# First stage of a fused vision tower: less VectorE work before the feed-forward, one mixed weight split later, one maximum in a wait

**Profiler page.** How to read it: one execution, slowest core, us unless ns; L and a number is a source line. 1 busy time by engine, 2 the same in 40 slices (tenths; PEclk the granted TensorE clock), 3 DMA queues, 4 the chain that set the end, 5 groups by cost and what they waited for, 6 DMA issues and landing times.

```text
span 236.8 us, 4972 instructions
## 1 busy us (share of the span) xinstructions
PE 206.9 (87%) x1967; PEld 133.3 (56%) x1967; DVE 194.3 (82%) x440; ACT 142.7 (60%) x226; POOL 55.6 (23%) x88
## 2 busy tenths in 40 slices
PE   8999989899999998899999895977779505999995
PEld 4998434436565897664789463522435203444885
DVE  0498999998698796859978899999898896888962
ACT  4115677536337979449543887989864295259630
POOL 7011300060011032130012304537560101330800
PEclk9999999999999999999999999999999965699999
DMA  6999600200000000000000000000000000000013
GB/s 210 376 411 236 186 0 8 94 0 1 3 3 0 3 4 0 3 0 3 0 3 0 1 3 0 6 0 3 0 0 3 0 0 3 1 0 0 3 33 102
DMA packets 4811, 10.07 MB, mean 43 GB/s; under 512 B 857, under 2 KB 2457, under 8 KB 4788
## 3 DMA queue, kind: packets, MB, share of 16 engines
q1 hardware_dynamic: 4644, 9.74, 12.7%
q10 hardware_dynamic: 144, 0.01, 0.0%
HBM read 8.96 MB, written 0.79 MB: 41 GB/s over the span
## 4 chain that ended last, share of the span: by engine, by line
PE 52%; DVE 31%; ACT 10%; issue 4%; POOL 1%; DVEq 0%; POOLq 0%; ACTq 0%
PE bank L1591 10%; PE bank L1580 9%; PE bank L1526 4%; DVE hh L962 3%; DVE amc L1337 3%; PE bank L1569 3%; PE bank L1888 2%; DVE hh L1395 2%; PE bank L1647 2%; PE bank L1620 2%; PE bank L1533 2%; PE bank L1684 2%; PE bank L1559 2%; PE bank L1706 2%; ACT x_sb L790 2%
## 5 line engine op out<-in xcount | busy, mean ns | idle before, releaser
L1580 PE MATMUL bank<-xt,ff_hl 128*128 128x512 f16 x120 | 27.5, 379 | 1.1 <-ACT xt L551 0.6
L1526 PE MATMUL bank<-ff_hl,eye 128*128 128x512 f16 (+1 forms) x95 | 25.4, 391 | 0.0
L570 ACT ACTIVATE pt<-bank,cols_sb,pw 128x512 f32<-128x512 f32 x24 | 17.9, 772 | 10.6 <-PE bank L1580 10.6
L1580 PEld LDWEIGHTS bank<-xt,ff_hl 128*128 128x128 f16 x120 | 11.4, 98 | 14.7 <-ACT xt L546 1.0
L962 DVE SCALAR_TENSOR_TENSOR hh<-pt,pw,hh 128x512 f16<-128x512 f32 x24 | 17.0, 747 | 0.3
L1647 PE MATMUL bank<-wp_sb,x_sb 128*128 128x192 f32 x96 | 17.1, 340 | 0.0
L1647 PEld LDWEIGHTS bank<-wp_sb,x_sb 128*128 128x128 f32 x96 | 16.7, 201 | 0.6 <-issue 0.3
L1559 PE MATMUL bank<-const_sb,amc 128*128 128x128 f32 x19 | 4.8, 307 | 14.0 <-DVE amc L1441 9.0
L454 POOL TENSOR_SCALAR var_eps<-mv 128x2 f32<-128x2 f32 x12 | 2.9, 238 | 50.9 <-DVE mv L889 50.9
L1526 PEld LDWEIGHTS bank<-ff_hl,eye 128*128 128x128 f16 x95 | 9.4, 104 | 9.0 <-issue 2.5
L1580 PE MATMUL bank<-xt,fc_hl 128*128 128x512 f16 x60 | 13.6, 379 | 0.2 <-ACT xt L845 0.2
(11 more groups left out here) (283 smaller groups left out, 520.4 us busy)
## 6 DMA issues: line engine op xcount, KB each, us to landing
x_sb<-in_x SPq DMA_DIRECT2D x7, 384.0 KB, 7.9
wide_in<-in_ff_w SPq DMA_DIRECT2D x1, 768.0 KB, 7.5
wide_in<-in_w_fc SPq DMA_DIRECT2D x1, 768.0 KB, 6.0
wp_sb<-in_patch_w SPq DMA_DIRECT2D x2, 288.0 KB, 3.6
wide_out<-in_ff_w SPq DMA_DIRECT2D x1, 576.0 KB, 9.8
win_sb<-in_w_in SPq DMA_DIRECT2D x1, 576.0 KB, 12.6
wide_out<-in_w_proj SPq DMA_DIRECT2D x1, 576.0 KB, 3.7
out<-xr SPq DMA_DIRECT2D x3, 192.0 KB, 2.6
```

The costliest lines, as they stand in the source:

```text
L570: act.activation(g32[:, n % PAIRS, :], bank[:, :], ACT.Gelu_apprx_tanh, bias=bias[:, m:m + 1], scale=scale).then_inc(s["g_ready"], 1)
L1526: pe.matmul(banks[(at[0] + ahead) % BANKS][:, 0:columns], eye16[:], w2, start=True, stop=True)
L1580: ins = pe.matmul(bank[:, :], w[:, z, c, 128 * m:128 * m + 128], xt[:, k, half(h)], start=n == 0, stop=n == len(products) - 1)
```

**Timings so far.**

| What | us |
|---|---|
| Median of 3 runs (lowest, highest) | 239.19 (239.05, 240.20) |
| The profiled execution's own time | 238.64 |
| Its span | 236.8 |
| Busy TensorE matmul, VectorE, ScalarE, GpSimd | 206.9, 194.3, 142.7, 55.6 |
| One high cast of a hidden block, VectorE L972 / ScalarE L560 | 0.48 / 0.71 |
| One low part of a hidden block, VectorE L962 | 0.75 |
| One step of `bound_of_hidden`, VectorE L989, L990 | 0.21 |
| Sum of a patch duo, VectorE L982 | 0.55 |
| Patch tiles 6 and 7, TensorE L1647: end of the last matmul | at 22.07 |
| Low part of the second duo, VectorE L918: end | at 21.12 |
| Maximum of `wide_out`, VectorE L1032: end | at 33.83 |
| Last projection add of the first half's x2, VectorE L1187, start | at 93.67 |

**Computes.**

```python
# T = 16*64 = 1024 tokens, D = 192, F = 768, 12 heads
h = tok(x)      # patches -> layer norm + positions -> ff -> window attention -> + -> ff -> +
h = h + attn(layernorm(h), w_in, w_out)         # fake-quantised attention
h = h + ffn(layernorm(h), w_fc, w_proj, alphas) # mixed weights W0 = w_fc*C0, W1 = w_proj*C1

# tok, the part at the head of the kernel
x = einsum('bchpwq,dcpq->bhwd', patches, patch_w) + patch_b
x = layernorm(x) * ln_g + ln_b + positions
y = gelu(x @ ff1_w + ff1_b) @ ff2_w + ff2_b     # first feed-forward
x = sparse_attn(y) + x
x = gelu(x @ ff1_w + ff1_b) @ ff2_w + ff2_b + x # second feed-forward

def fake_quant(x):                              # attn: weights, q, k, v, scores, ...
    scale = max(max(abs(x)), 1e-8) / 127
    return clip(round(x / scale), -127, 127) * scale
```

**Patch.**

- TensorE: patch tile 7 is done after the first half is turned; the five idle-filling matmuls (`warm(5)`) are gone. `stack` takes its 16 transposes duo by duo, low columns and both-part columns in turn, and gives both banks at the end. This `stack` serves all six stages that turn an input.
- VectorE: the sum of patch duo 2 goes ahead of the second duo's low part. `bound_of_hidden` of the first feed-forward goes to GpSimd. In the first half, five of the six high casts (before, three) are ScalarE's. The copy of `xT` leaves one step earlier.
- The high and low parts of the mixed `w_proj` are taken later: ScalarE's behind the table load, VectorE's behind the first `hidden_scale`.
- The maximum of the normalised duos 2 and 3, one reduction before, is two, that of duo 3 in the wait for its high part.

```diff
@@ -80,7 +80,7 @@
     def per_pair(s, h):
         return [(s, h, g) for g in range(PAIRS)]
 
-    t = [("patch", u) for u in (0, 1)] + red("w1") + [("patch", u) for u in (2, 3)] + stack("xT", 0)
+    t = [("patch", u) for u in (0, 1)] + red("w1") + [("patch", 2)] + stack("xT", 0) + [("patch", 3)]
     t += ff1("ff1", 0)[:5] + stack("xT", 1) + ff1("ff1", 0)[5:] + ff1("ff1", 1)[:1] + red("w2") + ff1("ff1", 1)[1:]
     t += ff2(0) + qkv(0)[:2] + [("mixA", i) for i in range(4)] + red("win")
     t += qkv(0)[2:4] + [("mixB", i) for i in range(3)] + [("mixC",)] + qkv(0)[4:]
@@ -454,7 +454,11 @@
                     link(pool.tensor_scalar(var_eps[:, a], mv[:, a, 1], LN_EPS, None, ALU.add))
                     pool.tensor_tensor(rstd[:, a], var_eps[:, a], neghalf[:, a], ALU.pow).then_inc(s["rstd_ready"], 1)
 
-            layer_norm_rstd(0)
+            layer_norm_rstd(0, (0, 1))
+            pool.wait_ge(s["amax_all"], REDUCTION["w1"])
+            link(pool.tensor_scalar(pw[:, 5:6], pw[:, 7:8], amg[:, 12:13], float(D), ALU.mult, ALU.mult))
+            pool.tensor_scalar(pw[:, 5:6], pw[:, 5:6], amg[:, 13:14], None, ALU.add).then_inc(s["bound_ready"], 1)
+            layer_norm_rstd(0, (2, 3))
             pool.wait_ge(s["dma_rows_late"], 16)
             pool.wait_ge(s["mixa_ready"], 1)
             pool.wait_ge(s["x1_ready"], DUOS)
@@ -659,7 +663,7 @@
                     act.wait_ge(s["wscale_ready"], 3)
 
             act.wait_ge(s["wscale_ready"], 2)
-            gelu("ff1", 0, cols_sb, pw[:, 12:13], pw[:, 17:18], second_half, highs={4: (1,), 5: (3, 5)})
+            gelu("ff1", 0, cols_sb, pw[:, 12:13], pw[:, 17:18], second_half, highs={4: (1,), 5: (2, 3, 4, 5)})
             act.wait_ge(s["dma_ff2"], 16)
             act.wait_ge(s["wscale_ready"], 4)
             high_weights(ff2_hl, wide_out[:], pw[:, 18:19])
@@ -694,12 +698,12 @@
             copy_score(1, 2)
             copy_score(1, 5)
             exponentials(1, (3, 2, 4, 5))
-            high_weights(pj_hl, wide_out[:], pm[:, 4:5])
             transposed_out(1, range(0, 2))
             act.wait_ge(s["dma_vb"], 16 * CHUNKS)
             context_out(0)
             transposed_out(1, range(2, PAIRS))
             table(ACT.Gelu_apprx_tanh)
+            high_weights(pj_hl, wide_out[:], pm[:, 4:5])
 
             def second_high(u):
                 act.wait_ge(s["x2up_ready"], u // 2 + 1)
@@ -949,14 +953,15 @@
                     ins.then_inc(s[signal], 1)
                 link(dve.tensor_scalar(down.bitcast(I32), p, float(TOP << 23), None, ALU.subtract))
 
-            hs = [0]
-
-            def split_hidden(up, between=lambda m: None):
+            hs, theirs = [0], [0]
+
+            def split_hidden(up, between=lambda m: None, by_act=(1, 3, 5)):
 
                 def low(n, ready):
                     m, h = n % FM, n // FM % 2
-                    if m % 2:
-                        dve.wait_ge(s["hhi_ready"], (n + 1) // 2)
+                    if m in by_act:
+                        theirs[0] += 1
+                        dve.wait_ge(s["hhi_ready"], theirs[0])
                     else:
                         need(ready)
                     dve.scalar_tensor_tensor(out=hh[:, 1, m, half(h)], in0=g32[:, n % PAIRS, :], scalar=up,
@@ -967,7 +972,7 @@
                 for m in range(FM):
                     n = hs[0]
                     hs[0] += 1
-                    if m % 2 == 0:
+                    if m not in by_act:
                         dve.wait_ge(s["g_ready"], n + 1)
                         ins = dve.tensor_scalar(hh[:, 0, m, half(n // FM % 2)], g32[:, n % PAIRS, :], up, None, ALU.mult)
                         now = mark(ins)
@@ -977,12 +982,18 @@
                     ready = now
                 low(n, ready)
 
-            def patch_out(u):
+            def patch_sum(u):
                 bank = full(dve, "patch", u)
                 dve.tensor_tensor(duo(xr, u), bank[:, 0:2 * D].rearrange("p (t n) -> p t n", t=2),
                                   over(row["patch_b"], 2), ALU.add).then_inc(s["xr_ready"], 1)
+
+            def patch_stats(u):
                 dve.wait_ge(s["xr_ready"], u + 1)
                 stats_of(xr, u)
+
+            def patch_out(u):
+                patch_sum(u)
+                patch_stats(u)
 
             def bound_of_hidden(dst, bound, weight):
 
@@ -1013,21 +1024,23 @@
             powers(amg[:, 12:13], pw[:, 16:17], pw[:, 8:9], "wscale_ready")
             first_affine(1, first_centre(1))
             dve.tensor_scalar(pw[:, 12:13], pw[:, 8:9], pw[:, 11:12], None, ALU.mult).then_inc(s["wscale_ready"], 1)
+            patch_sum(2)
             first_low(1)
             low_weights(ff1_hl, wide_in[:], pw[:, 16:17], "ff1w_ready")
-            patch_out(2)
+            patch_stats(2)
             patch_out(3)
             first_affine(2, first_centre(2))
             first_affine(3, first_centre(3))
             first_low(2)
             first_low(3)
-            bound_of_hidden(pw[:, 5:6], pw[:, 7:8], amg[:, 12:13])
+            dve.wait_ge(s["bound_ready"], 1)
             powers(pw[:, 5:6], pw[:, 17:18], pw[:, 9:10], "wscale_ready")
 
             def second_weights(m):
-                if m == 1:
+                if m == 0:
                     bank = full(dve, "xT", 1, 1)
                     dve.tensor_copy(xt[:, 0, half(1)], bank[:, 0:HALF // 2].bitcast(F16)).then_inc(s["xtb_ready"], 1)
+                if m == 1:
                     dve.wait_ge(s["dma_ff2"], 16)
                     dve.tensor_reduce(amc[:, 14:15], wide_out[:], AX.XY, ALU.max,
                                       apply_absolute_value=True).then_inc(s["amax_part"], 1)
@@ -1037,7 +1050,7 @@
                     dve.tensor_scalar(pw[:, 13:14], pw[:, 10:11], pw[:, 9:10], None,
                                       ALU.mult).then_inc(s["wscale_ready"], 1)
 
-            split_hidden(pw[:, 17:18], second_weights)
+            split_hidden(pw[:, 17:18], second_weights, by_act=range(1, FM))
             low_weights(ff2_hl, wide_out[:], pw[:, 18:19], "ff2w_ready")
             split_hidden(pw[:, 17:18])
 
@@ -1215,7 +1228,6 @@
             context_out(0, 0)
             context_out(0, 1)
             low_weights(fc_hl, wide_in[:], pm[:, 3:4], "fcw_ready")
-            low_weights(pj_hl, wide_out[:], pm[:, 4:5], "fcw_ready")
             projection_out(0)
             context_out(1, 0)
             second_scale(0)
@@ -1224,6 +1236,7 @@
                 dve.wait_ge(s["x2hi_ready"], u + 1)
                 second_low(u)
             hidden_scale(0)
+            low_weights(pj_hl, wide_out[:], pm[:, 4:5], "fcw_ready")
             projection_out(1)
             second_scale(1)
             link(dve.tensor_scalar(xs_a[:, 4:6, 0, :], duo(x2, 2), pw[:, 26:27], None, ALU.mult))
@@ -1290,14 +1303,15 @@
             normal_maxima(59, 1, 1)
             low_input(2, 0)
             norm(3, DUOS, "xn_ready")
+            normal_maxima(61, 3, 1)
             low_input(3, 0)
             feature_maxima(0, 0, qr)
             feature_maxima(0, 1, kr)
             bank = full(dve, "aT", 1, 1)
             dve.tensor_copy(xt[:, 0, half(1)], bank[:, 0:HALF // 2].bitcast(F16)).then_inc(s["aT1_ready"], 1)
             value_maxima(0)
-            need(normal_maxima(60, 2, 2))
-            dve.tensor_reduce(amc[:, 5:6], amc[:, 58:61], AX.X, ALU.max).then_inc(s["xn_part"], 1)
+            need(normal_maxima(60, 2, 1))
+            dve.tensor_reduce(amc[:, 5:6], amc[:, 58:62], AX.X, ALU.max).then_inc(s["xn_part"], 1)
             value_maxima(1)
             feature_maxima(1, 0, qr)
             feature_maxima(1, 1, kr)
@@ -1532,20 +1546,23 @@
                 for _ in range(n):
                     pe.matmul(banks[at[0]][:, :], hh[:, 0, 0, 0:128], zeros, start=True, stop=True)
 
-            def stack(stage, h, xs):
-
-                bank = begin(stage, h, 0)[:, :].bitcast(F16)
-                for z in range(2):
-                    for i in range(HT):
-                        ins = pe.transpose(bank[:, HALF * z + 128 * i:HALF * z + 128 * i + 128],
-                                           xs[:, HT * h + i, z, LOW:D], eye16[:])
-                end(ins)
-                bank = begin(stage, h, 1)[:, 0:HALF // 2].bitcast(F16)
-                for i in range(HT):
+            def stack(stage, h, xs, ready=lambda u: None):
+
+                lows = begin(stage, h, 0)[:, :].bitcast(F16)
+                both = begin(stage, h, 1, ahead=1)[:, 0:HALF // 2].bitcast(F16)
+                last = {}
+                for u in range(2):
+                    ready(u)
                     for z in range(2):
-                        ins = pe.transpose(bank[LOW * z:LOW * z + LOW, 128 * i:128 * i + 128],
-                                           xs[:, HT * h + i, z, 0:LOW], eye16[:])
-                end(ins)
+                        for i in (2 * u, 2 * u + 1):
+                            last[0] = pe.transpose(lows[:, HALF * z + 128 * i:HALF * z + 128 * i + 128],
```

(20 more changed lines are left out.)

**Forecast.** Up to 50 us the prediction put the chain of waits on VectorE, with TensorE close behind. Its terms summed as -1.1 - 0.9 + 0.4 = -1.6, so 237.6 us, range 236.6 to 238.8.

**Outcome.** Change in run time: -0.74%.

| | before | after |
|---|---|---|
| Median of 9 runs each, us (lowest, highest) | 238.84 (238.50, 240.20) | 237.70 (236.92, 238.09) |
| The profiled execution's own time, us | 238.64 | 237.70 |
| Its span, us | 236.8 | 235.9 |

The ratio is 0.9926, with a 95% interval of 0.9899 to 0.9953: the change made the kernel faster, by 1.1 us in the medians. The ratio's middle would be 1.8 us and its interval 1.1 to 2.4 us, so the runs show the direction and leave the size open between these. The forecast was 237.6 us.

The account below looks back on a forecast made before the run.

Parts of the forecast that it names:

- the first stage: Up to the queries: the output copy at 45.55 us should come about 1.1 us earlier and the queries with it: -1.1.
- the late split of `w_proj`: Ahead of the projection: ScalarE copies the turned context about 0.9 us earlier and TensorE's idle 0.92 closes: -0.9.
- the new order of the transposes: Third feed-forward and first turning of the normalised input: first bank after 12 transposes, not 8; ScalarE waits: +0.4 us.
- 2.0 us of work off VectorE: First stage: VectorE loses about 0.55 us (patch sum), 0.49 (two bound steps with gaps) and 0.96 (two casts).
- ScalarE's two extra casts: First stage: at 0.71 us each they hold up some low parts, so the output copy comes about 1.1 us earlier.
- VectorE's 1.41 us low part: Ahead of the projection: the low part, forecast as 1.4 us, lands in the 1.25 us wait, costing nearly nothing.
- The moved maximum: Maximum of the normalised duos: it fills a wait, but VectorE waits for ScalarE's feature copies behind it: 0.

**Why the forecast time was right, and which of its terms were not.**

The forecast was 237.6 us as the sum of -1.1 for the first stage, -0.9 for the late split of `w_proj` and +0.4 for the new order of the transposes. The measured median was 237.70, ratio 0.9926 (0.9899 to 0.9953). The direction and both sources of gain were right. But the total is as near as it is by luck: misses in the terms offset each other, and the forecast took its 1.6 us off 239.19 us, the median of three runs, where nine runs of the kernel before gave 238.84. The medians differ by 1.14 us and the two profiled executions by 0.90, not by 1.6.

**The main cause: the shorter first stage, 1.56 us.** From the low part of the second duo to the first query product the kernel before took 26.00 us and the kernel after 24.44. With the first stage's change alone the stretch was again 24.43 us and the kernel took 237.65 us against 238.89. It takes both VectorE's lighter queue and TensorE's earlier start: with two of the five casts back on VectorE the stretch was 25.21 us, and TensorE waited 0.91 us for VectorE; with patch tile 7 and the five fill matmuls back ahead of the first feed-forward it was 24.94 us, and VectorE waited 0.25 and 0.56 us for ScalarE's high parts and got the bank of its `xT` copy 0.22 us late.

**The term was under-sized, by 0.46 us.** The forecast took 2.0 us of work off VectorE (0.55 for a patch sum, 0.49 for two bound steps, 0.96 for two casts) and then expected only 1.1 to come out, because ScalarE's two extra casts should hold up the low parts. That step failed: from the start of the hidden split to the output copy VectorE had no wait, with five casts on ScalarE or with three. What was lost came before the split. VectorE waited 0.33 us for the last patch duo, which now comes later, and lost 0.1 around it, so the split began 0.64 us earlier (30.33 against 30.97) and not 1.0. The copy of `xT`, moved between the first cast and its low part, filled 0.12 us that VectorE had between them, so the maximum of the weights ended 0.77 us earlier (33.06 against 33.83). The two casts that ScalarE took over gave the other 0.79. They are not worth 0.96: a cast's record lasts 0.48 us, but where its own low part does not follow, the next instruction starts 0.39 to 0.40 us after the cast's start. Giving two casts back cost 0.77 us. The shares of the patch sum, the bound steps and the moved copy are read from the traces; no run takes them apart.

So VectorE's output copy began at 43.99 instead of 45.55. TensorE was ready just in time: its second half waits for the spread of the weight maximum and gained the same 0.77 us, its products ended at 44.82, the copy at 44.79, and the first query product began at 44.94 (before: products to 45.59, query product at 46.50 after a wait of 0.92 for VectorE). By these times the engines are level at the output copy.

**The late split: -0.9 forecast, -0.78 measured.** ScalarE's 1.24 us cast of `w_proj` stood ahead of its copy of the turned context, for which the first projection product waits. With the split moved and nothing else, the stretch to the first projection fell from 44.30 to 43.52 us and the kernel took 237.87 us against 238.89. VectorE's 1.41 us low part in a 1.25 us wait was free, as forecast: the stretch between the two projections stayed at 9.43 us.

**The transposes: +0.4 forecast, +0.98 measured.** The new order gives the first of the two banks later. The step that failed is the size of that delay and the number of places. The forecast let the first bank come half of 0.41 us later and charged that at two turnings. In fact, at the turning ahead of the third feed-forward, the first bank's copy starts 0.98 us after the first transpose instead of 0.65, because the two kinds of transposes, now in alternating groups of four, also run slower than in groups of eight: from the first transpose to the end of the last one 1.18 us against 0.95. And it cost at four places, since the longer turning also delays TensorE where no copy is waited for: 0.17, 0.36, 0.33 and 0.12 us, which happen to add up to 0.98 too. With the old order put back behind the first stage, those stretches fell by 0.97 us in all and the kernel took 236.22 us against 238.89, ratio 0.9893 (0.9840 to 0.9946).

**The clock: not in the forecast, +0.52 in the profiled execution.** Ahead of the spread of the scores' maximum (the small matmul that gives it to all partitions) stand 23 fill matmuls in TensorE's order, whose results nobody reads. In the profiled execution of the kernel before they took 5.14 us and the spread waited only for VectorE:

```profile
150.40 5.14 PE L1526 MATMUL bank<-ff_hl,eye 128*128 128x512 f16 x23
...
155.89 0.32 PE L1559 MATMUL bank<-const_sb,amc 128*128 128x128 f32 x1 [0.35 <-DVE amc L1340]
```

In that of the kernel after, the granted clock was lower, and the windows show it (us, then busy time of PE, PEld, DVE, ACT, POOL, granted clock, DMA share, GB/s):

```profile
147.00:149.00 2.00, 1.78 (x91) 1.47 (x80) 2.00 (x2) 2.00 (x5) 2.00 (x2) 0.78 0.04 8
149.00:151.00 2.00, 2.00 (x7) 0.66 (x6) 2.00 (x3) 2.00 (x5) 0.75 (x1) 0.50 0.01 4
```

and the fill took 6.41 us, while VectorE had its maximum at 154.02:

```profile
148.95 6.41 PE L1540 MATMUL bank<-ff_hl,eye 128*128 128x512 f16 x23
...
153.86 0.16 DVE L1354 TENSOR_REDUCE amc<-amc 128x1 f32<-128x7 f32 x1
...
155.19 0.27 PE L1576 MATMUL bank<-const_sb,amc 128*128 128x128 f32 x1
```

0.50 is the lower of the clock's levels, 1.2 GHz of 2.4. The change is not needed for it: in one series the executions of the kernel before had mean granted clocks from 0.950 to 0.971, and of the eight profiled executions of eight kernels the clock stayed at 1.00 there in three (the kernel before, the change with the old turnings, the change with three casts) and fell in five, among them the kernel before with only the `w_proj` split moved, where it cost 1.60 us. With 17 fill matmuls in place of 23 the clock fell as well, the spread was not held up, and the 2.80 us of an undisturbed execution were back. That is shown in the stretch; the total time of that run (ratio 0.9935, 0.9910 to 0.9961) doesn't resolve it. What decides in which execution the clock falls stays open. The Trainium skill (TensorE: Matmul & The Clock Gate, in "What's actually happening") says that the gate judges the array's recent activity at moments not tied to the kernel's start, so that the same kernel can meet it differently from run to run. The traces agree with that: in both profiled executions TensorE had idled almost alike ahead of the scores (1.16 us in the kernel before, 1.15 us in the kernel after, up to 145.10), and the clock fell in only one of them, between 147 and 149 us. That the gate's moments made the difference is not shown.

**The moved maximum: 0 forecast, 0.00 measured.** From the first product with `win_q` to the score maximum both kernels take 23.93 us. Half of the reduction left VectorE's queue there, 0.40 us of it, and VectorE waited 0.66 us for ScalarE's feature copy where it had waited 0.26.

The profile's own sum is -1.56 - 0.78 + 0.98 + 0.52 - 0.06 = -0.90 us. Against the forecast's -1.6, the first stage gave 0.46 more, the late split 0.12 less, the transposes cost 0.58 more, the clock 0.52, and 0.06 came at the end. The medians differ by 1.14. The times of one kernel spread by more than that: in one series the kernel before took from 238.53 to 241.47 us, and its executions with a mean granted clock of 0.971 all took under 239.2 while those with 0.950 took 240.7 or more.

**What to carry to other kernels.**

When an engine loses work, count an instruction from its start to the next one's start, which here was 0.39 to 0.40 us for a cast whose record lasts 0.48, then walk the queue to the next point where the other engine takes over. Here two engines were nearly level, and the lighter VectorE queue or TensorE's earlier start alone would have left part of the gain behind. A helper that is changed for one place is changed at each of its calls: `stack` serves eight turnings, two in the first stage and six behind it. The new transpose order cost 0.98 us at the later ones; with the old order kept there, those stretches were 0.97 us shorter. Whether the new order itself pays in the first stage was not run alone. Fill matmuls that stand ahead of a needed one should be sized with the lower clock in mind: 23 were in time only as long as the clock stayed up, and 17 were in time though it fell.

**What the runs showed of the hardware.**

- One kernel met different clocks in different executions: the kernel before took 238.53 us at a mean granted clock of 0.971 and 241.41 at 0.950. The 23 fill matmuls of 512 columns, the same in seven profiled kernels, took 5.14 us where the granted clock stayed at 1.00, and 6.41, 7.34, 7.35 and 7.68 us where it fell to 0.50 for a while.
- Sixteen transposes in two groups of eight (of 128 and of 64 columns) took 0.95 us; the same sixteen in four groups of four took 1.18 us.
- One cast of 128x512 on VectorE has a record of 0.48 us. The next instruction started 0.39 to 0.40 us after the cast's start where it did not read the cast's result, and 0.51 to 0.52 us after it where it was the cast's own low part.
